# A routing graph's scatter factored 256 by 25 instead of 384 by 17, with two PSUM banks for the experts' output

### Which function is being tuned?

```python
h = (x_flat @ W_gat).reshape(M, HEADS, NUM_EXPERTS)          # 4 heads, 4 experts
a_src = (h * att_src).sum(-1)
a_dst = (h * att_dst).sum(-1)
e = leaky_relu(a_src[src] + a_dst[dst], 0.2)
ee = exp(e - e_max[dst])
denom = segment_sum(ee, dst)
alpha = ee / (denom[dst] + 1e-16)
agg = segment_sum(h[src] * alpha[:, :, None], dst) + b_gat   # the scatter
scores = layernorm(agg).reshape(M, HEADS, NUM_EXPERTS).mean(1)
...
for ei in range(NUM_EXPERTS):                                # 4 experts
    hh = gelu(x @ W1[ei] + b1[ei])
    out = out + g[..., None] * (hh @ W2[ei] + b2[ei])
```

### What was edited?

The one-hot row of `lo` shrinks from 384 to 256 entries and that of `hi` grows from 17 to 25. A tile and part then need two matmuls of 25 x 20 = 500 columns instead of three of 17 x 20 = 340, and a product of VectorE has 2 x 500 = 1000 elements a partition instead of 680. ScalarE's masks have 256 entries a tile, so the shared `gr.iota` serves. `sums` takes two PSUM banks, and the bank that is freed becomes a second one for the experts' output `psY`; its wait for the last read is one unit later.

```diff
-L3 = 3 * P
-H3 = (NB + 2) // 3
+L3 = 2 * P
+H3 = NB // 2
...
-            nc.vector.memset(AGG[:, H3 - 1, 2, :], 0.0)
...
-        iota = m.sb("iota", [P, L3])
+        iota = gr.iota
...
-        sums = m.ps("sums", [P, 3, 512])
+        sums = m.ps("sums", [P, 2, 512])
...
-        psY = m.ps("psY", [P, 2, D])
+        psY = [m.ps(f"psY{s}", [P, 2, D]) for s in range(2)]
...
-                nc.vector.tensor_tensor(y[s][:, :, :], psY[:, :, :],
+                nc.vector.tensor_tensor(y[s][:, :, :], psY[s][:, :, :],
...
-            for b in range(3):
+            for b in range(2):
                 nc.vector.tensor_tensor(AGG[:, :, b, :], AGG[:, :, b, :],
                                         sums[:, b, 0:H3 * SC].rearrange("p (n c) -> p n c", c=SC), ALU.add)
...
-                wait(pe, y_ready, u_)
+                wait(pe, y_ready, u_ - 1)
                 for q in range(2):
                     for k in range(M0):
-                        done = nc.tensor.matmul(psY[:, q, :], hid[e % 2][:, k, q * P:(q + 1) * P],
+                        done = nc.tensor.matmul(psY[e % 2][:, q, :], hid[e % 2][:, k, q * P:(q + 1) * P],
...
                         for p in range(2):
-                            for b in range(3):
+                            for b in range(2):
                                 done = nc.tensor.matmul(
                                     sums[:, b, 0:H3 * SC], hot[:, t, b * P:(b + 1) * P],
...
-                AGG = q.sb("AGG", [P, H3, 3, SC])
+                AGG = q.sb("AGG", [P, H3, 2, SC])
```

More of the change, by code:

```diff
@@ L1305, in routing_with_experts @@
         wide_ready = m.sem("wide_ready")
-        iota_ready = m.sem("iota_ready")
         apart_ready = m.sem("apart_ready")
@@ L1407, in _ @@
             link.mark(nc.vector.tensor_scalar(pid[:, 1:2], gr.diff[:, 0:1], -1.0, float(P), ALU.mult, ALU.add))
-            nc.vector.tensor_copy(iota[:, 0:W], gr.iota[:, :]).then_inc(iota_ready, 1)
-            nc.vector.tensor_scalar(iota[:, W:L3], gr.iota[:, 0:P], float(W), None, ALU.add).then_inc(iota_ready, 1)
             link.done()
@@ L1561, in group @@
                     mark(n + 1, 0)
-            act.wait_ge(iota_ready, 2)
             mark(0, 0)
```

### Where does the old version spend its time?

How to read it: one execution, slowest core, us unless ns; L and a number is a source line. 1 busy time by engine, 2 the same in 40 slices (tenths; PEclk the granted TensorE clock), 3 DMA queues, 4 the chain that set the end, 5 groups by cost and what they waited for, 6 DMA issues and landing times. The chain is left out here.

```text
span 5525.3 us, 85529 instructions
## 1 busy us (share of the span) xinstructions
PE 4105.1 (74%) x27160; PEld 3689.7 (67%) x27160; DVE 3356.4 (61%) x6327; ACT 2137.7 (39%) x3673; POOL 2994.2 (54%) x2722
## 2 busy tenths in 40 slices
PE   3555555553799999999999992555555556489999
PEld 3444444443799999999999992444444444289999
DVE  6666666666577777777777778622222223667776
ACT  2000000001577777777777771200000000366666
POOL 1777777772666666666666660277777776000000
PEclk8778888886799999999999996788888888799999
DMA  3222222222222222212222225233333332110000
GB/s 103 50 50 50 49 50 49 49 49 66 63 41 44 45 42 42 45 40 42 44 45 42 42 43 189 87 97 98 97 99 97 97 97 79 72 35 19 23 19 17
DMA packets 182416, 332.24 MB, mean 60 GB/s; under 512 B 58802, under 2 KB 94876, under 8 KB 178140
## 3 DMA queue, kind: packets, MB, share of 16 engines
q0 software_dynamic: 99328, 177.64, 14.6%
q1 hardware_dynamic: 79180, 144.16, 7.9%
q10 hardware_dynamic: 3600, 6.56, 0.4%
HBM read 271.62 MB, written 56.53 MB: 59 GB/s over the span
## 5 line engine op out<-in xcount | busy, mean ns | idle before, releaser
L1395 POOL DMA_INDIRECT rgraph_rows<-t_src,rgraph_stage x1024 | 1190.4, 1163 | 700.8 <-DVE rgraph_val L1469 394.2
L504 POOL DMA_INDIRECT gin_rows<-t_row,gin_stage x832 | 850.9, 1023 | 494.3 <-issue 262.0
L1482 DVE TENSOR_TENSOR rgraph_wide<-rgraph_hoth,rgraph_part 128x680 fp32r<-128x680 f32 x1024 | 831.4, 864 | 359.8 <-PE rgraph_sums L1613 334.5
L504 POOL DMA_INDIRECT att_rows<-t_msg,att_stage x832 | 901.2, 1083 | 268.3 <-issue 266.2
L1613 PE MATMUL rgraph_sums<-rgraph_wide,rgraph_hot 128*128 128x340 f32 x6144 | 1022.5, 322 | 30.6 <-DVE rgraph_wide L1482 19.8
L1613 PEld LDWEIGHTS rgraph_sums<-rgraph_wide,rgraph_hot 128*128 128x128 f32 x6144 | 957.1, 188 | 43.6 <-DVE rgraph_wide L1482 26.0
L618 PE MATMUL att_psW<-att_val,att_hot 128*128 128x260 f32 x1664 | 578.8, 523 | 524.9 <-DVE att_val L559 309.7
L618 PE MATMUL gin_psW<-gin_rows,gin_hot 128*128 128x256 f32 x1664 | 562.0, 512 | 480.9 <-DMA gin_rows<-t_row,gin_stage 268.0
L618 PEld LDWEIGHTS att_psW<-att_val,att_hot 128*128 128x128 f32 x1664 | 439.2, 271 | 664.2 <-issue 565.3
L618 PEld LDWEIGHTS gin_psW<-gin_rows,gin_hot 128*128 128x128 f32 x1664 | 432.3, 266 | 610.6 <-issue 520.8
L1524 ACT ACTIVATE rgraph_hot<-rgraph_iota,rout_lo 128x384 fp32r<-128x384 f32 x1024 | 546.1, 604 | 276.3 <-PE rgraph_sums L1613 263.0
(11 more groups left out here) (268 smaller groups left out, 6092.8 us busy)
## 6 DMA issues: line engine op xcount, KB each, us to landing
rgraph_lob<-t_lo SPq DMA_DIRECT2D x128, 256.0 KB, 3.3
t_y<-rgraph_y SPq DMA_DIRECT2D x100, 256.0 KB, 2.3
addex_y<-t_y SPq DMA_DIRECT2D x25, 1024.0 KB, 4.9
rgraph_rows<-t_src,rgraph_stage POOLq DMA_INDIRECT x1024
att_rows<-t_msg,att_stage POOLq DMA_INDIRECT x832, 2.6
gin_rows<-t_row,gin_stage POOLq DMA_INDIRECT x832, 2.8
all_X<-x_in SPq DMA_DIRECT2D x1, 6400.0 KB, 21.4
t_hT<-proj_hT SPq DMA_DIRECT2D x25, 256.0 KB, 2.1
```

Of the source, the lines that this page charges most:

```text
L504: pool.indirect_dma_start(out=rows[s][:, t, :], out_offset=None, in_=table, in_offset=bass.IndirectOffsetOnAxis(ap=stage[s][:, t:t + 1], a ...
L1395: pool.indirect_dma_start(out=rows[s][:, t, :], out_offset=None, in_=table_src, in_offset=bass.IndirectOffsetOnAxis(ap=stage[s][:, t:t + 1 ...
L1482: done = nc.vector.tensor_tensor(wide[c % 2][:, p, :, :, :], hoth[:, tiles, :].unsqueeze(3).to_broadcast([P, TC, H3, SC]), part[:, p, tile ...
```

### How fast was the old version?

| What | Value |
|---|---|
| time, median of 3 runs | 5528.13 us (5525.81 to 5530.06) |
| profiled execution: its time, its span | 5527.16 us, 5525.3 us |
| TensorE matmul busy over the span | 4105.1 us (74%) |
| VectorE busy over the span | 3356.4 us (61%) |
| ScalarE busy over the span | 2137.7 us (39%) |
| first scatter matmul of six groups in a row, at | 2306.67, 2322.66, 2335.59, 2351.48, 2367.37, 2380.42 us |

### What did the forecast say?

Taken as bound by TensorE's order of work in the routing stage, with light groups turning VectorE-bound; per five groups +2.5 +1.0 -1.0 = +2.5 us, by 25 +62 us, giving 5590 us, range 5550 to 5622.

### Did it help?

Slower: a run takes 1.6% more time than it did.

| Kernel | Time, median (lowest to highest) | Ratio to before (95% interval) |
|---|---|---|
| before | 5527.86 us (5525.81 to 5530.06) | |
| changed | 5618.32 us (5617.73 to 5621.97) | 1.0165 (1.0147 to 1.0183) |

The change makes the kernel slower by 90.5 us. The profiled execution has a span of 5617.1 us, against 5525.3 before. The first scatter matmul starts at 1461.9 us before and at 1463.4 after, the last at 3350.1 and 3445.6: the stage grew by 94.0 us and holds the whole loss; the rest of the kernel gave back the difference.

What follows compares the result with a forecast made beforehand.

Steps and rivals of the forecast that it cites:

- The price of the product: VectorE in the routing stage: a wide product growing from 680 to 1000 elements takes 0.33 us more, eight a group.
- Light groups turn VectorE-bound: Groups with one expert part on TensorE go from about 13.0 to 14.25 us, +1.25 each, +2.5 per five groups.
- Heavy groups give back what the two groups behind the light ones lose: Per five groups: +1.0 us waiting behind light groups, -1.0 from three heavy groups saving 0.33 each.
- TensorE's saving: 32 matmuls at 222 ns, 7.10 us, replace 48 at 155 ns, 7.44: about 0.33 us less a group.
- The waits for the second pair: The group behind each light one waits 0.5 us more for VectorE's second pair of products: +1.0 us per five groups.
- The way to the other side: VectorE makes up light groups from heavy groups' slack; only TensorE's 0.33 us by 128 counts: 5486 us; faster 0.09.
- The second bank frees no wait: Experts' output on TensorE: the second bank was said to free waits that the rows do not show; no size given.

### Why the prediction had the right direction and two thirds of the size

The forecast was 5590 us, 62 us slower, in a range of 5550 to 5622; the time is 5618.32 us, 90.5 slower, near the upper end.

The main cause is VectorE's longer product, 863 to 1196 ns, eight a group. With that product alone made longer in the kernel before, the kernel took 107.8 us more; with that product alone put back to its old length in the changed kernel, it took 18.8 us less than before. The one-hot row of `hi`, 25 entries wide in both, therefore costs nothing that shows. The two parts, +107.8 and -18.8, add up to 89.0, and the whole change measured 90.5. That this is so close is partly luck, as the kernel with the longer product alone has 7 stretches at half clock and the changed one 15.

The scatter runs in periods of five groups: three heavy ones, with two expert parts on TensorE, and two light ones, with one. By the steps of the forecast:

- **The price of the product** was set at 0.33 us each; it measured 0.333. The Trainium skill, "VectorE: DVE Perf Modes", section on the TRN2 errata, has (N + 151) / 0.96 ns for a float32 addition of two tensors; the estimate from it is 866 and 1199 ns for 680 and 1000 elements, and the traces agree (863 and 1196).
- **Light groups turn VectorE-bound**: right in mechanism, too small in size. The chain runs from the group's first matmul to the reading of the pick (the terms that TensorE selects for the next group), to the next group's first product, to TensorE's restart. It was forecast at 7.1, 4.8 and 2.35 us, 14.25 in all; in the group shown it measured 7.25, 4.81 and 2.36, 14.42. First light groups come in two lengths by turns, 12.76 and 13.05 us before and 14.42 and 14.66 after; the forecast took 13.05 as its base and 14.25 for the new length. Over 25 periods the first light group grew by 1.61 us and the second by 1.31, 2.93 together where 2.5 was said: 73 us in all instead of 62.
- **Heavy groups give back what the two groups behind the light ones lose**: right in sum, but both terms were too large. TensorE's saving was forecast at 0.33 us a group, from 155 ns for a matmul of 340 columns and 222 for one of 500. The starts of the blocks give 158 and 231 ns, 0.19 us a group, and the kernel with the short product and the 500-column matmuls gained 0.15. The waits for the second pair, forecast at 1.0 us a period, cost about 0.8 (an estimate: the 0.20 below and three savings of 0.19). At full clock the three heavy groups together changed by -0.04 us a period on average; in the periods without other disturbance they lost 0.20 (15.99, 15.89 and 15.89 us became 16.22, 16.04 and 15.71).
- **The clock was not in the sum at all.** The forecast had TensorE at full clock throughout, as in the profile before. The stops at the end of the first light group, 1.7 to 2.1 us, are followed in 15 of 25 periods by 3.4 us at 1.2 GHz, and the group behind lasts 17.4 instead of 16.2 us: 15 x 1.15 = 17 us. When ten matmuls that nobody reads filled such a stop, the half-clock stretches went, 14 of 14, and the stage was 16.7 us shorter. The Trainium skill, "TensorE: Matmul & The Clock Gate", section on what is actually happening, says that TensorE's clock is gated to half unless it has been busy, and names these two states; the trace agrees, 0.50 and 1.00. What sets the 15 periods apart from the other ten is not shown.
- **The ends of the stage** were left out too: its first group and what follows the last whole period grew by 4.6 us.
- **The way to the other side**, VectorE making up the light groups from the heavy groups' slack, did not happen: VectorE still stood idle ahead of its products for 25.6 us in 300, 22.0 of them for TensorE's sums, but this did not shorten the light groups. That the two buffers of `wide` and the place of the pick, in the middle of the scatter, hold it back is how the timeline reads; it was not tried.
- **The second bank frees no wait**: right. With a single bank for the experts' output the changed kernel was 92.5 us slower than before, against 90.5, and its stage was 1.3 us shorter.

Light groups 73, heavy groups -1, clock 17 and ends 5 make the stage's 94.0 us. The forecast's 62 had only the first of these, and that too small.

### What carries over to other kernels?

Where one engine is 99% busy and another 75%, look at the shortest round of the schedule before moving work to the second: VectorE was idle for 3.6 us a group on average here, but the chain that ends a light group had only 0.4 us to spare (TensorE went on 2.04 us after VectorE began the two products it needed, and they take 1.64), and it became the limit at once. Time matmuls by the starts of their blocks, not by columns: fewer, wider matmuls saved 2.5% of the scatter's TensorE time, while the product that feeds them grew by 39%. And when a change opens stops of TensorE in a stage that had few, check the granted clock behind them.

### What did the runs show of the hardware?

- In the changed kernel 15 of 24 stops of TensorE of 1.82 to 2.07 us were followed by 3.4 us at half clock; its stops of 1.18 us never were, nor one of 1.73, nor the stops of up to 1.75 us in the kernel before. In the kernel with the longer product alone 7 of the stops of 1.94 to 1.96 us were, and none of those of 1.6 to 1.7.
- In 14 of the 15 cases the fall came after TensorE had started again, 0.5 to 1.6 us later (at 2347.6 us, with the stop over at 2347.05); in one it came 0.1 us before. So most of the half clock falls on busy matmuls, and not on the idle stretch.
- A float32 matmul of 500 columns starts every 231 ns at full clock, one of 340 every 158 and one of 256 every 117 (24 from 2345.41 to 2348.21 us in the kernel before).
